# Scores set ahead of the transposes of the probabilities, and maxima ahead of the low parts, in windowed attention

## The diff under test

On TensorE the scores of the next head are issued ahead of the transposes of the probabilities of this one, and on VectorE the maxima of the next head ahead of the low part of the probabilities of this one. The very first turn keeps its order. Waits and instructions are the same.

```diff
@@ TensorE, attention
             def group(i, first, last):
                 for g in range(KV):
-                    transpose_prob(i, g)
+                    if first and g == 0:
+                        transpose_prob(i, g)
                     if not (last and g == 3):
                         scores(i + (g + 1) // KV, (g + 1) % KV)
+                    if not (first and g == 0):
+                        transpose_prob(i, g)
                     if not (last and g >= 2):
                         project_q(i + (g + 2) // KV, (g + 2) % KV)
@@ VectorE, attention
                     if last and g == 3:
                         weights_of(dve, early, sp[0])
-                    prob_lo(i, g)
+                    if first and g == 0:
+                        prob_lo(i, g)
                     if not (last and g == 3):
                         maxes(*nxt)
+                    if not (first and g == 0):
+                        prob_lo(i, g)
                     if last and g == 2:
                         tile_sum(dve, early)
```

## The computation

```python
# x: (4, 1024, 256), 16 query heads, 4 key heads, head size 128, windows of 64
q = (x @ Wq).reshape(B, nb, WIN, HK, nrep, HD)
k = (x @ Wk).reshape(B, nb, WIN, HK, HD)
v = (x @ Wv).reshape(B, nb, WIN, HK, HD)
kcat, vcat = with_window_before(k), with_window_before(v)    # 128 keys for 64 queries
scores = jnp.einsum('bnqhrd,bnkhd->bnhrqk', q, kcat) * scale
scores = jnp.where(allowed, scores, NEG)
attn = jax.nn.softmax(scores, axis=-1)
out = jnp.einsum('bnhrqk,bnkhd->bnqhrd', attn, vcat)
x = layernorm(x + out.reshape(B, T, H * HD) @ Wo)
x = layernorm(x + ffn(x))      # 8 experts, the top 2 weighted, low-rank parts
```

## Where the time went without the edit

| | before |
|---|---|
| time, median of 3 | 1172.78 us (1171.68 to 1173.58) |
| profiled execution | 1172.16 us, span 1170.4 us |
| TensorE busy | 1153.6 us (99%) |
| VectorE busy | 857.6 us (73%) |
| ScalarE busy | 623.7 us (53%) |
| chain that ended last | TensorE 89%, VectorE 5%, ScalarE 3%, issue 2% |
| granted TensorE clock | 0.995 of full speed |

### One profiled run, no edit

One profiled execution on the slowest core, in us unless ns is written; L12 is line 12 of the kernel. 1 busy time (PEld: TensorE's weight loads), 2 busy tenths in 40 slices (PEclk: granted clock), 3 DMA queues, 4 the chain that ended last, 5 costly groups with the idle time before them and its releaser, 6 DMA issues.

```text
span 1170.4 us, 24074 instructions
## 1 busy us (share of the span) xinstructions
PE 1153.6 (99%) x8290; PEld 1078.3 (92%) x8290; DVE 857.6 (73%) x2595; ACT 623.7 (53%) x1788; POOL 67.8 (6%) x81
## 2 busy tenths in 40 slices
PE   9999999999999999999999999999999999999995
PEld 8999999999999999999999999888888888888884
DVE  6786676676676766766766788778778787788776
ACT  7766666665656656566666668434333333333321
POOL 4000000000000000000000002300000000000000
PEclk9999999999999999999999999999999999999997
DMA  7040100101101001001001001302021120202001
GB/s 225 19 156 10 36 13 23 36 0 36 35 1 36 27 9 36 27 9 36 13 23 36 9 18 60 121 1 73 21 73 40 62 68 29 72 18 72 19 19 36
DMA packets 38480, 48.33 MB, mean 41 GB/s; under 512 B 2472, under 2 KB 27752, under 8 KB 38440
## 3 DMA queue, kind: packets, MB, share of 16 engines
q1 hardware_dynamic: 38440, 47.83, 12.7%
HBM read 34.15 MB, written 12.88 MB: 40 GB/s over the span
## 4 chain that ended last, share of the span: by engine, by line
PE 89%; DVE 5%; ACT 3%; issue 2%; DMA 0%; POOL 0%; DVEq 0%; POOLq 0%; SPq 0%; ACTq 0%
PE bank L97 73%; PE bank L652 9%; PE bank L670 5%; PE bank L720 1%; DVE raw L1656 1%; ACT attn_prob L815 1%; ACT wo_area L1565 1%; DVE raw L1648 1%; DVE wo_area L1616 1%; PE bank L712 1%; DVE raw L1665 1%; ACT raw L1555 1%; DVE raw L1682 0%; DMA raw<-wk 0%; DVE attn_neg_s L986 0%
## 5 line engine op out<-in xcount | busy, mean ns | idle before, releaser
L815 ACT ACTIVATE attn_prob<-attn_neg_s,attn_neg_max 128x128 f32<-128x128 f32 x512 | 198.8, 391 | 110.3 <-DVE attn_neg_max L986 110.3
L97 PE MATMUL bank<-x1t_in,split_area 128*128 128x256 f32 x1908 | 241.7, 282 | 0.9 <-DVE split_area L959 0.7
L97 PEld LDWEIGHTS bank<-x1t_in,split_area 128*128 128x128 f32 x1908 | 229.0, 188 | 1.4 <-DVE split_area L959 0.9
L97 PE MATMUL bank<-wo_area,attn_o_sb 128*128 128x256 f32 x1536 | 189.8, 280 | 0.0
L97 PEld LDWEIGHTS bank<-wo_area,attn_o_sb 128*128 128x128 f32 x1536 | 181.5, 188 | 0.2
L959 DVE TENSOR_TENSOR turned<-bank,turned 128x512 fp32r<-128x512 f32 x128 | 82.5, 686 | 100.0 <-ACT turned L801 99.8
L1565 ACT ACTIVATE wo_area<-raw 128x512 fp32r<-128x512 f32 (+1 forms) x96 | 60.7, 632 | 159.9 <-DVE raw L1665 95.7
L97 PE MATMUL bank<-wo_area,split_area 128*128 128x512 f32 x552 | 142.9, 393 | 2.1 <-DVE wo_area L1616 1.8
L801 ACT ACTIVATE turned<-bank 128x512 fp32r<-128x512 f32 x128 | 69.8, 594 | 127.6 <-PE bank L670 127.6
L652 PE MATMUL bank<-attn_kt,attn_q_sb 128*128 128x128 f32 x1024 | 124.8, 275 | 0.0
L97 PEld LDWEIGHTS bank<-wo_area,split_area 128*128 128x128 f32 x552 | 101.2, 188 | 25.0 <-DVE wo_area L1616 5.4
(11 more groups left out here) (177 smaller groups left out, 1659.1 us busy)
## 6 DMA issues: line engine op xcount, KB each, us to landing
attn_xt_raw<-x_t SPq DMA_DIRECT2D x16, 256.0 KB, 2.6
attn_x_res<-x SPq DMA_DIRECT2D x16, 256.0 KB, 2.8
x_dram<-x_cur SPq DMA_DIRECT2D x16, 256.0 KB, 3.0
x1t_dram<-x1t_cur SPq DMA_DIRECT2D x16, 256.0 KB, 2.1
x1t_in<-x1t_dram SPq DMA_DIRECT2D x8, 512.0 KB, 6.9
ffn_x_res<-x_dram SPq DMA_DIRECT2D x8, 512.0 KB, 3.8
out<-ffn_summed SPq DMA_DIRECT2D x7, 512.0 KB, 2.9
raw<-wo SPq DMA_DIRECT2D x4, 512.0 KB, 5.1
```

The costliest lines, as they stand in the source:

```text
L97: last = eng.matmul(out, stationary(a, c), moving(b, c), start=start and m == 0, stop=stop and m == n - 1, skip_group_check=True)
L815: last = act.activation(out, src, ACT.Exp, bias=neg_max[:, n:n + 1], scale=-1.0, accum_out=row_sum[:, n:n + 1])
```

## On the chip

About level: a run takes 0.18% more time than it did.

After the change the kernel took 1174.62 us (median of 16 runs, 1173.59 to 1175.64), before 1172.55 us (16 runs of the same measurement): a ratio of 1.0018, 95% interval 1.0011 to 1.0025, so 2.1 us longer. The profiled execution has a span of 1172.8 us against 1170.4 us, at the same granted clock of 0.995.

What follows compares the result with a forecast made beforehand. TensorE was taken to set the time in steady attention, with 0.2 us of waits between 60 and 690 us. Losses of 0.4 us (first group) and 1.3 us (last) summed to 1.7 us: 1174.5 us, range 1172.0 to 1177.3 us.

Steps and rivals of the forecast that it cites:

- 0.4 us lost in the first group: Second turn: scores issued first wait for query copies until 27.37 us, so the next projection starts at 30.0 instead of 29.6 us.
- nothing in the steady turns: Some 60 steady attention turns: the exchanges only spend or free slack on TensorE and VectorE, so no time is gained or lost.
- 1.3 us in the last group: Third turn: the probabilities' copy 1.70 us later, less 0.43 us ScalarE idle time, delays exponentials and the last transposes by 1.3 us.
- the room that was read from the rows: Steady turn: low parts of the probabilities end at about 248.6 us, 1.1 us before the value product at 249.76 us.
- forecast to start where they did: Steady turn: exponentials stand behind the probabilities' copy on ScalarE, ending 1.70 us later, and still start at about 247.8 us.
- the missing cover: Last group's third turn: no query projection on TensorE hides the low parts of the probabilities; no separate size was given.
- The strongest counter-argument: Attention: earlier query copies and 1.7 us more room remove 0.05 us stalls in 60 turns, about 1170 us; over 0.2% faster: 0.08.

## Afterwards

### Why the prediction was right, and where its parts were off

The forecast was 0.4 us lost in the first group, nothing in the steady turns and 1.3 us in the last group, 1174.5 us in all; 1174.62 us was measured, against 1172.55 us before. **The main cause of the loss is the last group's third turn**: with the old order put back in that one turn the kernel took 1173.32 us, 1.3 us less. With the first and the last group both in their old order it took 1172.69 us, no different from the 1172.61 us of before.

**The steady turns have the room that was read from the rows.** The forecast let the low parts end 1.1 us ahead of the value product; they ended at 259.03 us, 1.15 us ahead of the 260.18 us at which it began. The exponentials, forecast to start where they did, began 3.39 us behind the start of the turn instead of 3.60 us, early enough. By the matmul rows TensorE waits nowhere between 60 and 690 us.

**The last group: right size, half of the mechanism.** The forecast moved the exponentials by 1.70 us for the later copy, less 0.43 us of idle time, 1.3 us. They moved from 3.44 to 4.68 us behind the start of the turn (723.54 - 720.10 before and 725.81 - 721.13 after), 1.24 us. That ScalarE does not pass the late copy by is the reason. By the Trainium skill ("TensorE: Matmul & The Clock Gate", the section on the architectural detail of the array) ScalarE and VectorE take their queues strictly in order; this trace agrees for ScalarE: exponentials whose maxima were done stood behind that copy and the weight split after it, with no idle time ahead of them where there were 0.43 us before. But the wait that came first was another: with no queries to project between them, the value product stood right behind the transposes and waited 0.97 us (1.21 us at its weight load) for their low parts. The forecast named the missing cover and then priced the exponentials alone. The two are not added, since both hang on the same late transposes: the value product added 1.20 us, and when the next transposes wanted the probabilities these had made up most of their delay against a TensorE that was late itself; up to the next value product, with 0.38 us of wait at those transposes, 0.19 us more were added.

**The first group: the step was right, its sequel was missed.** Scores ahead of transposes waited 0.51 us for the copies of the queries in the second turn, and the next projection began 0.46 us later (30.06 against 29.60 us), as forecast (0.4); against the value product ahead of it, which had begun 0.10 us earlier, it was 0.56 us. The queries of this turn then ran at the quicker pace, 2.81 instead of 2.91 us, which gave 0.1 us back; the new order does not bring that, since the three other traces with this order in this turn have 2.91 us there, among them that of the kernel that differs in the last group's third turn alone. The next turn gave 0.29 us back: before, its transposes had begun late in the middle, at the same kind of idle time as the last two rows below. Then two waits appeared that nothing forecast. ScalarE splits output weights in this group, behind the copy of the probabilities and ahead of the exponentials and of the copies of the queries; all of this moved with the transposes, so the second halves of the key and of the value projection waited for the last query copy. The matmul rows do not show it, the weight loads do (weight loads of TensorE in the first group, after):

```profile
45.55 1.48 PEld L97 LDWEIGHTS bank<-x1t_in,split_area 128*128 128x128 f32 x12 [0.25 <-ACT attn_q_sb L826]
...
58.34 1.24 PEld L97 LDWEIGHTS bank<-split_area,x1t_in 128*128 128x128 f32 x6 [0.50 <-ACT attn_q_sb L826]
```

The keys took 3.13 us to the next piece of work instead of 2.82, the values 3.13 instead of 2.75. The first group cost 0.85 us in the two traces, and 0.95 us in the one with the slower queries, not 0.4. The Trainium skill ("Trainium Kernel Development and Optimization", Performance Expectations) calls matmul busy time a bad measure of how close a kernel is to its limit, since matmuls are pipelined, and counts the busy share of the weight loads among the good ones. This trace agrees in kind, for single waits: matmuls whose modelled ends ran over the gap hid both waits, and the list of waits by matmul had none of them.

**"Nothing gained, nothing lost in the steady turns" was wrong by terms that nearly cancel.** Lost: 0.96 us from 91 to 637 us, 0.08 us for each of 12 groups. The transposes and scores together were even 0.005 us shorter (2.574 against 2.579 us), but the 24 query matmuls of the fourth turn took 2.91 instead of 2.81 us. These matmuls started every 118 ns instead of every 113 ns. With the old order in the fourth turn of every group the kernel took 1173.37 us, 1.25 us less than the whole change, and the pace of 113 ns came back, worth 1.2 us between the traces from 91 to 637 us; with the old order there on TensorE alone it came back as well. Given back: 0.36 us up to group 14, where the second half of the key projection had waited for a query copy (0.2 us by the matmul rows, 0.4 us by the weight loads), and 0.31 us in the first steady group: 0.41 us at its second turn, whose transposes had begun late in both halves before the change, less 0.1 us for slower queries in its first turn (weight loads of TensorE before, idle time in brackets):

```profile
71.65 0.42 PEld L670 LDWEIGHTS bank<-ident,attn_prob 128*128 128x128 f32 x4 [0.22 <-issue]
...
72.25 0.42 PEld L670 LDWEIGHTS bank<-ident,attn_prob 128*128 128x128 f32 x4 [0.18 <-issue]
```

Neither stands in the trace after. All five traces in which these turns have the new order lack both, and the two in the old order have both, so they go with the order; by which of the exchanged pieces, no run took apart.

**The sum** in the two traces is 0.85 - 0.31 + 0.96 - 0.36 + 1.39 = 2.5 us, less 0.1 us from the start of the kernel: the 2.4 us between the spans, where 2.1 us were timed. The forecast of 1.7 us left out 0.45 us of loss in the first group, 0.3 us net in the steady ones and 0.1 us in the last group. That its 1174.5 us lies within 0.1 us of the time measured is partly luck: it was added to a median of three runs of the kernel before, 1172.78 us, where 16 runs gave 1172.55 us, and in the last group the wait that it priced was not the one that cost most, though of nearly the same size. That the loss lies mainly in the last group's third turn is not luck.

**The strongest counter-argument**, that earlier scores and earlier query copies take small stalls of 0.05 us out of each turn, came true in two places only: the wait for a query copy in group 14 and the late transposes of the first steady group went. The other turns had no such stalls, and became longer by 0.02 us on the mean.

What stays open: what sets the pace of the queries. The order on TensorE changed it in the fourth turn of every steady group, but is not enough to fix it. In the kernel before all four turns have transposes, scores, queries, and in the steady groups from the second on only the fourth runs at 113 ns; its second wait was ruled out, since one more wait ahead of the queries of the other three turns left them at 118 ns and the kernel at 1172.29 us.

### What to carry to other kernels

When TensorE has no gaps, an exchange of neighbours in a steady loop moves mostly slack (here 0.3 of the 2.4 us between the traces came from it); what it costs is decided in the turns that lack a piece of work or have extra work (first, last), so price each of these by itself, with every wait that hangs on what is moved later, the nearest consumer first. Follow a delay on an in-order engine to all that stands behind it there: here one later copy moved exponentials and query copies, and the key and value projections waited for those. Read the waits of the weight loads as well as those of the matmuls.

### What the runs showed of the hardware

The same 24 matmuls (128 x 256, with 24 weight loads) start either every 113 ns or every 118 ns and keep the pace through the turn: 2.81 or 2.91 us. Between 91 and 637 us the granted clock was 1.00 in the traces before and after, and these matmuls waited for nothing. In all seven traces of this case the fourth turn of the steady groups 1 to 13 has the pace that went with its order on TensorE: 113 ns with the transposes first, 118 ns with the scores first. The instructions alone do not fix it. The queries at about 16 us stand ahead of every changed turn: they ran at 113 ns in the kernel before and at 118 ns after, and again at 113 ns in the kernel that differs from the one after in the last group's third turn alone. The Trainium skill ("TensorE: Matmul & The Clock Gate", Back-to-back issue gap) has one gap for a matmul by itself, columns / 2.4 + 2.5 ns, an estimate of 109 ns for 256 columns, and says that the spacing in a stream is set by weight load and matmul together; the two paces here are 4 and 9 ns above that estimate.
